# Ten PSUM banks per pass and group in causal attention, and a last chunk normalised through TensorE

### What does this kernel compute?

```python
xn = layernorm(x)                                    # x: 32 x 512 x 256, f32
Q, K, V = xn @ Wq.T + bq, xn @ Wk.T + bk, xn @ Wv.T + bv      # 16 heads of 16
Q, K = rope(Q), rope(K)
scores = where(causal, Q @ K.T / 4, -1e9)            # per head, 512 x 512
attn = softmax(scores) @ V @ Wo.T + bo
prev = xn shifted by one token (zeros first)
xr, xk = mu_r * xn + (1 - mu_r) * prev, mu_k * xn + (1 - mu_k) * prev
ffn = sigmoid(xr @ W_r.T) * (square(relu(xk @ W_k.T)) @ W_v.T)
out = x + attn + ffn
```

### What does the change do?

The scores of a group take ten banks per pass. In the maximum pass a product of 256 columns of which the reader needs 128 is written first, and the next product in that bank overwrites the other half. In the exponential pass each product of the last key tile (256 columns, 128 read) shares its bank with one of the second key tile (384 columns), which overwrites its unread half; ScalarE then reads the two with an instruction each, so there are 14 exponentials per group, where there were 12. The key tiles are worked in the order 0, 1, 3, 2. For the second half of the features of the last sequence, the inverted sums go by one DMA into 8 partitions, an f32 product with a matrix of ones and zeros spreads them over 128, VectorE multiplies from PSUM, and the output product is one f32 product per tile and not three of parts. The last group's numerators are copied from ScalarE's DMA queue. The table AT is a new one throughout, with weights and the residual loaded earlier, and HELPED is changed.

```diff
-TURNS = 12
-EXPS = 12
+TURNS = 10
+EXPS = 10
 ...
 AT = {
...
-    "load_y": [56, 329, 1097, 1282],
+    "load_y": [17, 50, 836, 1320],
...
+    "rows": [1342],
+    "B": [1351],
+    "normalize_last": [1353],
...
-    "load_w": [2, 3, 6, 8, 50, 57, 93],
+    "load_w": [2, 3, 6, 8, 11, 13, 16],
...
 HELPED = {
-    "center": (0, 1, 3, 4, 6, 7, 8, 12, 14, 15),
-    "mul_QA": (0,),
-    "mul_QB": (0, 1),
-    "mul_KA": (0,),
-    "mul_KB": (2,),
-    "normalize": (3, 7),
+    "center": (3, 6, 7, 8, 13),
+    "mul_QA": (0, 1),
+    "mul_QB": (0, 1, 3),
+    "mul_KA": (0, 3),
+    "mul_KB": (0,),
+    "normalize": (1, 3),
     "rope_add_q": (0, 1),
     "rope_add_k": (0,),
-    "split_q_lo": (0,),
-    "split_k_lo": (0, 1, 2),
-    "ksq_lo": (0, 2),
-    "y_gate": (1,),
-    "attn_lo": (0, 2, 3, 5, 6, 7),
+    "split_q_lo": (1, 2),
+    "split_k_lo": (0, 1, 2, 3),
+    "ksq_lo": (0, 1, 2, 3),
+    "y_gate": (1, 3),
+    "attn_lo": (2, 3, 5),
 }
-EXP_UNITS = [(kt, 2 * r + s, 1) for kt in (0, 1) for s in range(2) for r in range(2)]
-EXP_UNITS += [(kt, 2 * r, 2) for kt in (2, 3) for r in range(2)]
-TURN_TILES = [(0, 1), (0, 1), (2,), (2,), (3,), (3,)]
+KEY_ORDER = (0, 1, 3, 2)
+EXP_UNITS = [((0, s, 1, 0, 0),) for s in range(2) for r in range(2)]
+EXP_UNITS += [((3, s, 1, 2 * P, P), (1, s, 1, 0, 0)) for s in range(2) for r in range(2)]
+EXP_UNITS += [((2, 0, 2, 0, 0),) for r in range(2)]
+TURN_TILES = [((0, 0, 0), (0, 2, P)), ((1, 0, 0), (1, 2, P)), ((0, 1, 0), (1, 1, 2 * P)), ((0, 3, 0),), ((1, 3, 0),)]
...
+                elif name == "rows":
+                    sp.wait_ge(recip_done[1], B)
...
+                    sp.dma_start(x_in[0:SLOTS, 0:2, :].rearrange("h b (a t) -> h (b a) t", t=64), sums[1][:, :]).then_inc(rows_in, 16)
...
+            def last_tokens(bank, a0):
+                pe.wait_ge(free["B"], 1)
+                pe.wait_ge(o_in, 16)
+                for half in range(2):
+                    at = P * (a0 + half)
+                    last = nc.tensor.matmul(bank[:, D * half:D * half + D], rec[:, 1, at:at + P], last_o,
+                                            start=False, stop=half == 1)
+                return last
...
+                for j, qt, col in TURN_TILES[t // 2]:
+                    keys, slot = max(2 * P, P * (qt + 1)), slots_of(g) + j
+                    last = nc.tensor.matmul(bank[:, col:col + keys], q_stack[n % 2][rows, slot, P * qt:P * qt + P],
                                             k_stack[n % 2][rows, slot, 0:keys], start=True, stop=True)
...
+                elif name == "B":
...
+                    nc.tensor.matmul(bank_of("B", k), spreads[:, :], x_in[0:SLOTS, 0:2, :].rearrange("h b t -> h (b t)"), start=True, stop=True).then_inc(full["B"], 1)
...
+                for part, (kt, j, heads, _, _) in enumerate(EXP_UNITS[u]):
...
+                    last = nc.scalar.activation(p_of(group, kt)[:, h0:h0 + heads, :], view, ACT.Exp, scale=DK ** -0.5)
+                last.then_inc(exp_done, 1)
...
+                elif name == "num_last":
+                    act.wait_ge(av_copied, GROUPS)
...
+                    gather(act, NG - 1)
...
+                elif name == "normalize_last":
...
+                    nc.vector.tensor_tensor(rec[:, 1, :], bank_of("B", 0), num[:, 1, :].bitcast(F32),
+                                            ALU.mult).then_inc(free["B"], 1)
```

More of the change, by code:

```diff
@@ L100 @@
[L100 to L106, removed]
@@ L187 @@
-    "read_QB": [59, 146, 318, 756],
-    "mul_QB": [62, 149, 323, 777],
-    "read_KA": [89, 168, 404, 865],
-    "mul_KA": [111, 172, 461, 868],
-    "read_KB": [112, 166, 591, 948],
-    "mul_KB": [115, 190, 598, 956],
-    "warm": [4, 7, 10, 13, 16, 19, 21, 27, 30, 33, 34, 36, 38, 40, 249, 251, 1463, 1466, 1467, 1469, 1475, 1477,
-        1478, 1479, 1482, 1483, 1485, 1490, 1493, 1494, 1496, 1497, 1498, 1499, 1500, 1501, 1502, 1503],
+    "aggr": [21, 105, 177, 326],
+    "rstd": [24, 109, 180, 384],
@@ new lines @@
+    "T0": [39, 124, 223, 642],
+    "T1": [42, 126, 209, 630],
+    "rope_add_q": [72, 167, 369, 779],
+    "rope_add_k": [96, 218, 578, 908],
+    "split_q": [76, 199, 388, 822],
+    "split_q_lo": [111, 222, 476, 829],
+    "split_k": [99, 238, 591, 930],
+    "split_k_lo": [142, 271, 651, 960],
+    "read_V0": [90, 166, 585, 893],
+    "read_V1": [121, 165, 647, 850],
+    "read_K0": [103, 221, 481, 819],
+    "read_K1": [94, 169, 612, 1045],
+    "square": [107, 244, 791, 1154],
+    "ksq_hi": [117, 269, 798, 1164],
@@ new lines @@
+    "ksq_lo": [123, 277, 808, 1290],
+    "read_R0": [136, 280, 657, 1337],
+    "read_R1": [118, 251, 681, 1175],
+    "read_F0": [227, 451, 968, 1343],
+    "read_F1": [157, 359, 977, 1340],
+    "load_y": [17, 50, 836, 1320],
+    "y_bias": [131, 146, 934, 1339],
+    "y_gate": [237, 640, 981, 1356],
+    "recip": [472, 596, 789, 912, 1038, 1165, 1287, 1336],
+    "spread": [477, 609, 796, 921, 1048, 1168, 1296],
+    "spread_read": [499, 638, 820, 958, 1090, 1193, 1314],
+    "rows": [1342],
@@ new lines @@
+    "B": [1351],
+    "normalize_last": [1353],
+    "read_O0": [733, 1013, 1278, 1360],
+    "read_O1": [740, 1010, 1274, 1363],
+    "QA": [51, 140, 307, 735],
+    "QA+": [59, 147, 309, 739],
+    "QB": [47, 145, 313, 688],
+    "QB+": [57, 148, 317, 691],
+    "KA": [71, 178, 376, 785],
+    "KA+": [73, 181, 379, 790],
+    "KB": [55, 168, 537, 862],
+    "KB+": [83, 176, 542, 867],
+    "V0": [62, 159, 560, 882],
+    "V0+": [74, 161, 562, 887],
+    "V1": [101, 143, 634, 839],
+    "V1+": [106, 162, 637, 844],
@@ new lines @@
+    "K0": [65, 202, 468, 794],
+    "K0+": [86, 216, 473, 800],
+    "K1": [69, 152, 588, 1035],
+    "K1+": [78, 164, 604, 1040],
+    "R0": [110, 268, 644, 1325],
+    "R0+": [116, 273, 650, 1332],
+    "R1": [93, 235, 667, 1158],
+    "R1+": [97, 242, 674, 1166],
+    "F0": [212, 428, 939, 1309],
+    "F0+": [220, 432, 961, 1330],
+    "F1": [129, 352, 956, 1307],
+    "F1+": [134, 355, 965, 1311],
+    "O0": [725, 998, 1262, 1346],
+    "O0+": [728, 1007, 1272, 1358],
+    "O1": [730, 996, 1265, 1341],
@@ new lines @@
+    "O1+": [738, 1002, 1269, 1357],
+    "stats": [12, 14, 18, 20, 77, 79, 98, 100, 149, 151, 153, 156, 263, 283, 294, 310],
+    "center": [27, 29, 31, 28, 114, 115, 113, 122, 183, 182, 193, 203, 478, 482, 546, 580],
+    "load_x": [0, 0, 46, 84, 133, 137, 240, 246],
+    "sum": [380, 438, 534, 579, 709, 765, 801, 870, 969, 1006, 1086, 1146, 1267, 1270, 1323, 1329],
+    "num": [445, 462, 501, 586, 741, 803, 841, 903, 1039, 1093, 1128, 1172, 1280, 1305, 1331],
+    "num_last": [1327],
+    "normalize": [524, 658, 853, 980, 1138, 1229, 1328],
@@ new lines @@
+    "attn_hi": [649, 670, 964, 997, 1190, 1235, 1333],
+    "attn_lo": [652, 677, 974, 1000, 1196, 1250, 1334],
+    "load_o": [1123],
+    "store": [737, 757, 1116, 1163, 1344, 1347, 1364, 1366],
+    "hi_T0": [41, 127, 230, 646],
+    "low_T0": [43, 135, 239, 648],
+    "hi_T1": [45, 132, 213, 636],
+    "low_T1": [52, 139, 219, 653],
+    "load_q": [82, 87, 89, 92, 119, 141, 204, 207, 210, 214, 243, 265, 521, 527, 539, 544, 584, 666, 828, 881, 886,
+        888, 892, 898],
+    "load_k": [104, 108, 112, 144, 150, 154, 247, 254, 260, 270, 311, 314, 601, 605, 608, 619, 654, 660, 938, 942,
+        967, 973, 976, 979],
@@ new lines @@
+    "max": [170, 171, 172, 173, 190, 191, 192, 194, 195, 197, 198, 225, 226, 229, 231, 250, 257, 259, 279, 285,
[8 rows of a table added]
+    "turn": [174, 179, 184, 188, 196, 201, 205, 208, 211, 215, 217, 234, 241, 245, 248, 256, 267, 274, 286, 292,
[9 rows of a table added]
+    "high": [228, 300, 363, 423, 483, 563, 631, 702, 784, 863, 948, 1027, 1069, 1151, 1199, 1257],
+    "low": [233, 305, 367, 427, 487, 565, 633, 704, 787, 869, 953, 1034, 1073, 1157, 1206, 1260],
+    "exp_pe": [249, 252, 253, 255, 262, 264, 281, 282, 284, 298, 322, 327, 328, 330, 341, 342, 343, 344, 361, 365,
[8 rows of a table added]
@@ new lines @@
+    "exp": [258, 261, 266, 272, 275, 278, 289, 290, 293, 318, 329, 333, 337, 339, 346, 351, 353, 356, 368, 374,
[8 rows of a table added]
+    "mask": [276, 295, 301, 320, 360, 386, 392, 398, 415, 436, 441, 453, 475, 507, 512, 516, 543, 571, 590, 593,
[7 rows of a table added]
+    "copy": [378, 435, 486, 567, 673, 734, 786, 846, 959, 1001, 1075, 1136, 1222, 1263, 1312, 1326],
+    "send_hi": [232, 304, 366, 434, 488, 566, 643, 705, 788, 866, 952, 1032, 1074, 1156, 1202, 1261],
+    "send_lo": [236, 308, 375, 430, 495, 570, 645, 713, 792, 875, 963, 1037, 1082, 1161, 1212, 1264],
@@ new lines @@
+    "blank_q": [1, 138],
+    "blank_k": [0, 4],
+    "blank_v": [26],
+    "spreads": [1008],
+    "load_w": [2, 3, 6, 8, 11, 13, 16],
+    "load_trig": [9],
+    "load_bo": [53],
+    "w_hi": [23, 33, 35, 49, 54, 63, 67, 95, 125],
+    "w_lo": [38, 48, 56, 58, 60, 70, 81, 102, 130],
+    "shares": [36],
+    "wide": [75],
+    "bias": [120],
+    "bias_add": [128],
+    "read_QA": [66, 158, 315, 744],
+    "mul_QA": [68, 160, 349, 759],
```

(131 more changed lines are left out.)

94 lines of the change are left out of this document (2 added, 92 removed), and 84 rows, old and new, of the table AT.

### What does the profiler show before the change?

The page is one execution under the profiler, slowest core; times in us unless marked ns, Lnnn a source line. Parts: engine busy times, 40 slices in busy tenths (PEclk is TensorE's granted clock), DMA queues, the critical chain, the costliest instruction groups (busy, mean ns, idle before and its releaser), DMA issues.

```text
span 243.6 us, 5457 instructions; the slowest of 8 cores (242.3 to 243.6 us)
## 1 busy us (share of the span) xinstructions
PE 238.0 (98%) x1840; PEld 165.4 (68%) x1840; DVE 186.8 (77%) x660; ACT 160.3 (66%) x318; POOL 133.3 (55%) x140
## 2 busy tenths in 40 slices
PE   5999999999999999999999999999999999999989
PEld 2578989877767566566976766768676576564854
DVE  7777883798798898999686696989989999830322
ACT  7555758717776786876755877686837968896110
POOL 5201314799979691944306886797316383755530
DMA  5673979005965310455830002576951314013142
GB/s 141 204 165 116 257 203 192 1 0 126 213 149 135 84 28 2 125 127 155 190 98 2 10 21 75 152 192 175 187 154 31 106 35 137 5 30 85 36 129 89
DMA packets 20348, 26.58 MB, mean 109 GB/s; under 512 B 4320, under 2 KB 11104, under 8 KB 20320
## 3 DMA queue, kind: packets, MB, share of 16 engines
q1 hardware_dynamic: 20176, 26.22, 42.6%
q10 hardware_dynamic: 144, 0.01, 0.1%
HBM read 8.79 MB, written 2.36 MB: 46 GB/s over the span
## 4 chain that ended last, share of the span: by engine, by line
PE 79%; DVE 10%; SPq 5%; DMA 2%; issue 2%; POOL 1%; ACT 0%; POOLq 0%; DVEq 0%; ACTq 0%
PE ring_ps L616 17%; PE ring_ps L604 16%; PE av_ps L714 13%; PE ring_ps L698 10%; PE ring_ps L681 10%; DVE ring_ps L902 7%; PE av_ps L725 6%; PE ring_ps L629 4%; SPq L548 4%; DMA rec<-rscratch 2%; PE ring_ps L749 2%; PE ring_ps L741 1%; DVE mx L902 1%; SPq L556 1%; DMA rscratch<-sums 1%
## 5 line engine op out<-in xcount | busy, mean ns | idle before, releaser
L902 DVE CUSTOM_DVE_ANT_0 ring_ps<-ring_ps,causal 128x128 f32<-128x128 f32 (+3 forms) x256 | 117.7, 520 | 12.5 <-PE ring_ps L681 11.3
L681 PE MATMUL ring_ps<-k_stack,q_stack 62*128 62x256 f32 (+2 forms) x256 | 52.4, 354 | 0.7 <-issue 0.6
L698 PE MATMUL ring_ps<-q_stack,k_stack 64*128 64x256 f32 (+2 forms) x256 | 52.0, 355 | 0.3 <-DVE mx L902 0.3
L698 PEld LDWEIGHTS ring_ps<-q_stack,k_stack 64*128 64x128 f32 x256 | 32.0, 185 | 16.5 <-issue 7.1
L681 PEld LDWEIGHTS ring_ps<-k_stack,q_stack 62*128 62x128 f32 x256 | 32.0, 185 | 12.7 <-issue 4.5
L773 ACT ACTIVATE p_first<-ring_ps 128x512 f32<-128x512 f32 x64 | 34.4, 605 | 3.0 <-PE ring_ps L698 2.8
L902 DVE DVE_READ_ACCUMULATOR2_ANT mx<- 128x1 f32 x256 | 35.8, 140 | 0.0
L773 ACT ACTIVATE p_second<-ring_ps 128x384 f32<-128x384 f32 x64 | 27.9, 495 | 3.1 <-PE ring_ps L698 2.9
L725 PE MATMUL av_ps<-causal 128*128 128x512 bf16 x76 | 20.2, 420 | 2.5 <-POOL xa_lo L1005 2.5
L1024 POOL TENSOR_SCALAR_AFFINE_SELECT p_second<-p_second 128x512 f32<-128x512 f32 x16 | 10.4, 651 | 20.0 <-ACT p_second L773 20.0
L773 ACT ACTIVATE p_third<-ring_ps 128x512 f32<-128x512 f32 x32 | 18.2, 609 | 3.3 <-PE ring_ps L698 3.3
(11 more groups left out here) (154 smaller groups left out, 616.4 us busy)
## 6 DMA issues: line engine op xcount, KB each, us to landing
q_stack<-parts_q SPq DMA_DIRECT2D x24, 256.0 KB, 4.3
k_stack<-parts_k SPq DMA_DIRECT2D x24, 256.0 KB, 4.4
x_in<-in_x SPq DMA_DIRECT2D x8, 256.0 KB, 5.2
y<-in_x SPq DMA_DIRECT2D x4, 512.0 KB, 5.6
num<-av_sb SPq DMA_DIRECT2D x64, 32.0 KB, 2.0
rec<-rscratch SPq DMA_DIRECT2D x8, 256.0 KB, 3.9
out_x<-y SPq DMA_DIRECT2D x8, 256.0 KB, 2.8
trig_sb<-in_trig SPq DMA_DIRECT2D x1, 512.0 KB, 7.5
```

The source lines that it names most:

```text
L681: last = nc.tensor.matmul(bank[:, 2 * P * a:2 * P * a + keys], q_stack[n % 2][rows, slot, P * qt:P * qt + P], k_stack[n % 2][rows, slot, 0 ...
L698: last = nc.tensor.matmul(exp_view(group, u)[:, h, :], k_stack[n % 2][rows, slot, P * kt:P * kt + P], q_stack[n % 2][rows, slot, q0:S], st ...
L902: last = nc.vector.tensor_tensor_reduce(out=bank[:, col:col + keys], in0=bank[:, col:col + keys], in1=causal[:, S - keys:S], scale=1.0, sc ...
```

### How long did it take before?

| | |
|---|---|
| time, median of 3 runs | 245.22 us (245.03 to 245.26) |
| the profiled execution: its own time, its span | 245.33 us, 243.6 us |
| spans of the eight cores | 242.3 to 243.6 us |
| granted clock of TensorE | 1.000 on all cores |
| busy: TensorE, VectorE, ScalarE, GpSimd | 238.0, 186.8, 160.3, 133.3 us |
| maxima on VectorE (L902), reading of the accumulator | 117.7 us, 35.8 us (256 each) |
| score products, maximum pass, exponential pass | 52.4 us, 52.0 us (256 each) |
| last product with V ends | 224 us |

### Faster or slower?

The edit cost 0.66% of the run time.

The changed kernel is not faster: it takes 1.0066 times the time before (95% interval 1.0037 to 1.0096), so about 246.9 us where the kernel before takes 245.24 us. The plain median of all its 16 runs is 261.54 us, because in ten of them some cores had a mean granted clock of only 0.82 to 0.89; the ratio leaves those runs out. The forecast was 236.2 us.

What follows compares the result with a forecast made beforehand. The prediction took a ring of seven banks through TensorE, VectorE and ScalarE to bound the kernel between the head and the last pass. 245.2 less 4 us (ring) and 5 us (tail) gave 236.2 us, between 231.0 and 241.5.

Steps and rivals of the forecast that it cites:

- Ring-bound, VectorE 90% busy, products hiding waits: Middle stretch: seven banks passed through TensorE, VectorE, ScalarE set the pace; TensorE records cover 39.88 of 40 us, hiding waits.
- The ring gives 4 us: Middle, 24 to 215 us: four of 24 bank turns per group go, giving 4 us.
- idle time of VectorE (10% of a stretch): Middle: about 19 us idle between 24 and 215 us, less 7 us added work, a third of it had.
- About 7 us more work on VectorE: Shared steps newly placed: some 7 us more on the busiest of the three helpers, at 0.69 us for 128x512.
- The rival forecast: Added VectorE work on the maxima's path: 7 us more in middle, 5 back at end, 247 us; slower 0.06.
- The tail gives 5 us: Kernel's end: chain of 9.5 us becomes 5.8, 3.7 less, plus about 1.3 us from the sync queue.
- priced at 5.8 us: Tail's new chain: DMA 1.9, spreading product 1.06, multiply 0.7, four f32 products 1.8, hand-overs 0.3 us.
- the 1.3 us for the copies that left the sync queue: Tail: last copies of num leave the sync queue and one issue replaces two, about 1.3 us gained.

Runs made afterwards that it cites:

- the first experiments: Against the kernel before (245.5 us): packing of both passes 252.4 us, new last chunk 246.25, both 254.3; changed kernel with TensorE's last steps reordered 246.6.

### Why was the prediction wrong?

**The main cause.** The time stayed where it was because neither part of the change takes away what sets it. Fewer bank turns free nothing by themselves: with the packing of the maximum pass alone on the table of steps of the kernel before (the old order) the kernel took 247.3 us against 245.1 us, with both passes packed 252.4 us against 245.5 us. The new table of steps, with its new sharing of work, wins most of that back, but in the changed kernel the last copy of the attention sums (ScalarE's copy of the last group's out of PSUM, in the median of the eight cores) still starts at 224.65 us where it started at 223.45. And the new path of the last chunk shortens what comes behind that copy from 19.5 to only 18.8 us, because TensorE's backlog, the path of the first chunk (the first half of the features, which still goes through DRAM) and warm products (which compute nothing that is used) stand in its place.

**Where the 1.2 us before the last copy were lost.** In the median of the eight cores, ScalarE reads the turned maxima of the first group at 54.8 us before and 56.6 us after: 1.8 us lost at the start. From there to the same step of the last group it takes 156.4 us before and 155.2 us after: 1.2 us gained. From there to the last copy it takes 12.2 and 12.9 us: 0.7 us lost again. Whether the 1.2 us come from the packing or from the new placing is not shown.

**Ring-bound, VectorE 90% busy, products hiding waits: half right.** The forecast took the middle to be bound by the ring of banks, with waits hidden under overlapping product records. Summed from the start of each product to the next start, the score products took 64.8 us before on core 1 and take 62.2 us after (64.4 and 62.2 us in the median of the cores), so time was hidden there. But that is all that came, and the transposes (+1.9 us on core 1) and the projections and the layer beside (+1.6 us) lost it again.

**"The ring gives 4 us": the first step that failed.** Four bank turns of 24 per group go, and I took 4 us for that. On the old order the packing costs time, and in the changed kernel the stretch between first and last group is only 1.2 us shorter. I took idle time of VectorE (10% of a stretch) as what the packing could give back. VectorE's idle time before its maxima did fall on core 1, from 12.5 to 9.8 us (the number behind the second bar, before and after), but less than half of that became time:

```profile
L902 DVE CUSTOM_DVE_ANT_0 ring_ps<-ring_ps,causal 128x128 f32<-128x128 f32 (+3 forms) x256 | 117.7, 520 | 12.5 <-PE ring_ps L681 11.3
```

```profile
L949 DVE CUSTOM_DVE_ANT_0 ring_ps<-ring_ps,causal 128x128 f32<-128x128 f32 (+3 forms) x256 | 117.0, 518 | 9.8 <-PE ring_ps L715 9.4
```

The packing also has a price that I didn't read from the diff: exponentials of the last key tile now come in the turns of the second tile, into a buffer of which there is one. With both passes packed on the old order ScalarE waited 5.0 us for V products to free it; in the changed kernel, which places the steps anew, 0.8 us.

**About 7 us more work on VectorE: right, if a little small.** It is 195.8 against 186.8 us on core 1, 9 us more. The rival forecast put this work on the path of the maxima, 7 us added in the middle and 5 us back at the end, and gave 247 us. Its number fits the measured 246.9 us, but by luck: the two terms came out as 1.2 us lost and 0.7 us won, and the slowest core makes up the rest. Whether the added work costs anything was not tested by itself.

**The tail gives 5 us: 0.7 came, the second step that failed.** The old path of the inverted sums, through DRAM and back, took 9.5 us from its write to the last output product, and it did leave the chain. The new path (one transfer, spreading product, multiply, output products) was priced at 5.8 us and takes 8.1 us on core 1 of the changed kernel (229.33 to 237.44 us). Its own terms held within 0.2 us; what was missing is waiting, 1.8 us before the spreading product and 0.5 us before the output products. And of the 1.3 us for the copies that left the sync queue some 0.5 came: on core 1 the inverted sums are sent 4.6 us behind the last copy, where the second of their two transfers was sent 5.1 us behind it.

- TensorE works off its list in order. With the new last chunk alone its chain has no DMA: 5.89 us of products of the layer beside, then output, warm and spreading products. The old DMAs had lain in the shade of this list for most of their length, and the warm products that filled the rest of the wait stayed.
- The first chunk still goes through DRAM, and its products come first. In the changed kernel its read-back lands at 226.5 us, and the multiply and the split bring its products to 231.95 us, while the inverted sums of the last chunk have landed at about 231.4 us. With 1.31 us of warm products behind them, the spreading product starts at 233.26 us.
- I stopped adding at the last output product. In the median of the cores it ends 14.3 us behind the last copy before and 12.8 us after, 1.5 us sooner. Behind it stood 4.76 us of warm products on core 1, and they, not the store, ended the kernel; without them the kernel before takes 243.75 us, 1.4 us less. Such a list moves along with the product before it, so it doesn't hide a gain; but in the changed kernel it is two steps longer, 5.61 us, and this takes 0.85 of the 1.5 us back.

With the new last chunk alone and all but three of the warm products of the last stage taken out, the kernel took 242.16 us, 0.9882 of the time before; 0.6 of these 1.2% come from the trailing warm products alone. So the new path of the chunk, with the fillers before it gone, is worth about 1.5 us (0.9943 less 0.9882), a third of what I forecast. The kernel before without its fillers was not run, but between 229.11 us and its last output product its chain has none of them.

**The start.** The first maxima are turned 2.1 us later on core 1 (ScalarE reads them at 57.1 us, before at 55.0). The chain of the changed kernel there goes through the input of the third sequence and its normalisation, where that of before is TensorE's list without a gap up to 46.7 us:

```profile
34.42 6.28 DMA x_in<-in_x
...
41.06 0.41 DVE stats L989
```

This load can start only when the transposes of the second sequence have read the buffer. The new table has these at 33 us, where they stood at 26 us, and so the load is issued 6 us later than before (first line before, second after):

```profile
27.94 1.24 SPq L487 DMA_DIRECT2D x_in<-in_x  x2
```

```profile
33.94 0.93 SPq L502 DMA_DIRECT2D x_in<-in_x  x2
```

That the 2.1 us are the price of this was not tried.

**The slowest core.** In the profiled execution of the changed kernel core 2 lost 3.2 us against its neighbours by the last copy (227.9 against 224.65 us). At 172.17 us VectorE's multiply after a read-back lasted 2.73 us (0.67 us on the seven other cores), the maxima behind it came late, and TensorE stood still for 1.56 us; then its clock was at half for 3.4 us. The timeline of core 2, and its stretches (granted clock behind the GpSimd column):

```profile
172.17 2.73 DVE L459 TENSOR_TENSOR rec<-num,rec 128x512 f32<-128x512 f32 x1 [0.36 <-DMA rec<-rscratch]
...
174.83 0.69 DVE L949 CUSTOM_DVE_ANT_0 ring_ps<-ring_ps,causal 128x512 f32<-128x512 f32 x1
...
175.63 0.50 PE L715 MATMUL ring_ps<-k_stack,q_stack 62*128 62x512 f32 x1 [1.56 <-DVE mx L949]
```

```profile
172.00:175.00 3.00, 1.87 (x14) 1.04 (x10) 2.83 (x2) 1.64 (x4) 2.36 (x1) 1.00 0.97 235
175.00:176.00 1.00, 0.37 (x1) 0.18 (x1) 1.00 (x3) 1.00 (x3) 0.00 (x0) 1.00 0.08 23
176.00:180.00 4.00, 4.00 (x21) 3.95 (x21) 1.43 (x5) 1.64 (x6) 1.84 (x4) 0.57 0.03 6
```

TensorE was busy for 0.37 us between 175 and 176 us, and at 176.3 us the granted clock went from 1.0 to 0.5; products of 256 columns then started 0.21 us apart, and 0.12 us apart when it was back. The Trainium skill (TensorE: Matmul & The Clock Gate, Part 1: The HAM clock gate) tells of two clocks, 1.2 and 2.4 GHz, of which the lower is what an idle TensorE gets. The trace agrees: the fall came after the stop, and to half. Why this multiply was slow on one core is open. The DMA share of 0.97 in that stretch doesn't explain it, as core 1 had 0.99 there and its multiply took 0.67 us. The time goes by the slowest of eight cores: in the six executions of the changed kernel that the ratio uses, its span was 243.6 to 246.7 us, with a median of 244.95; in 19 executions of the kernel before, measured beside the first experiments, 243.1 to 244.4 us, with a median of 243.7.

### What carries over to other kernels?

A shorter transfer is worth only the distance to the next thing that ends at the same place, above all the backlog of an engine that works in order: sum what stands in its list between the last input and the step in question, fillers included. Products that compute nothing and were placed to fill a wait become the wait once it is shortened, so place them anew, or leave them out, together with the shortening. Read the chain to its very last piece as well: here 4.8 us of such products closed it, and leaving them out gave 1.4 us without any other change. A free share of an engine isn't time that fewer turns of a buffer ring give back. Try the packing of two results into one bank alone, on the old order, before a new order is built on it.

### What did the runs show of the hardware that was not expected?

- No product slowed when the 11 or 13 warm steps behind the last output product were left out: the time from the last copy to the end fell by 1.8 us in both kernels. The granted clock did fall to 0.5 on every core, in the kernel before between 239.7 and 242.0 us, but TensorE's last product had ended by 238.4 us.
- The f32 spreading product (8 rows, 512 columns) took 1.05 us and the four f32 output products of 256 columns 1.73 us together: the terms of the forecast for TensorE itself, 1.06 and 1.8 us, held.
- One VectorE multiply that took 2.1 us longer than on the other cores, with the 3.4 us at half clock that followed TensorE's stop, made a core the slowest of the eight: 246.7 against 243.6 us (median of its die).
